# Vision tower on one core: another order of each engine's instructions, other PSUM banks, and banks of their own for the two ends

## The chip, the cores and the metric

The kernel runs on 1 core of one Trainium2 chip. The metric is the device time of one execution in microseconds; smaller is better. Of the kernel before there are three timed runs and one profiled execution. Everything below is float32.

## The reference, cut to what matters

Sixteen images of 64 channels and 56 x 56 pixels go through three stages. `_L0_tok_ref` gates 3 x 3 patches, `_L0_attn_ref` is linear attention with two RMS norms, `_L0_ffn_ref` is a mixture of six experts of which each token takes two. A class token is put in front of the pixels.

```python
# _L0_tok_ref: t is the unfolded input, 9 x 64 numbers for each pixel
h1 = relu(t @ W1 + b1);  s = sigmoid(h1 @ W2 + b2);  out = (t * s) @ W3 + b3
# _L0_attn_ref on layernorm(h)
q, k = elu(q) + 1, elu(k) + 1
kv = einsum('bnhd,bnhm->bhdm', k, v);  z = 1 / (q . sum(k) + eps)
h = x + (q . kv . z) @ w_out + b_out;  return h + rmsnorm(h, w_norm2)
# _L0_ffn_ref on layernorm(h)
expert_logits = softmax(relu(f @ router_w1 + rb1) @ router_w2 + rb2);  top_w, top_i = top_k(expert_logits, 2)
h1 = relu(f @ ew1 + eb1);  h2 = relu(h1 @ ew2 + eb2);  expert_out = h2 @ ew3 + eb3
combined = sum(sel * softmax(top_w))
```

## The kernel before

**Tiling.** Two images lie side by side, one on partitions 0 to 63, the other on 64 to 127. Each pair of images is cut into 7 chunks of 8 rows, 448 pixels; 8 pairs make 56 blocks. Block number 57 of the later stages is the class tokens (`CLS_T`), and block 0 of the attention's first half is them too.

**Stages.** The program has three pipelined parts, each working on another block at the same time:
- part one, block `s`: `w1(s, 0..4)` (matmuls at L368, L372), `hidden` (ScalarE, L971), `w2(s, 0..4)` (L431, L435), `gate_tanh` (L979), `gate_pixels` (VectorE, L1387, writes `gated`), `w3(s, 0..4)` (L449, L452), `unfold_out` (L986);
- part two, block `r`: `center_a` (L483), `tokens_a` (L460), `channels_u` (L467), `q_prod` (L516), `kv_prod` (L529), `kv_outer` (L551); then, six or seven steps later, since the attention needs the sum over a whole image, `attention(t)` (L582), `att_channels` (L467), `out_proj` (L620), `residual` (L1527), the norms on GpSimd and VectorE, `channels_y` (L467);
- part three, block `f`: `router` (L642), `logits` (L667), 21 small VectorE steps `gates_part(f, 0..20)`, `gates_channels` (L698), a round through DRAM (`save_gates`, `spread_gates`) that spreads the gates over the partitions, then `expert_h1(f, 0..2)` (L748), `expert_h2` (L787), `gate_hidden` (VectorE, L1705), `expert_out` (L812), `expert_bias` (L797), `result` (L1716), `out_tokens` (L834), `out_sum` (L1729), `store_out`.

`s`, `r` and the others are plain numbers in a list of calls: `w2(s, 0)` makes units 0 and 1, `w2(s, 1)` units 2 and 3, and so on; `w2(s, 4)` makes unit 8.

**Shapes on TensorE.** Matmuls come in four tilings of the array, which the trace shows as rows * columns: 128*64 (two images side by side in columns: w1, w3, expert_out, router, kv_outer), 64*128 or 64*112 (side by side in rows: w2, expert_h1, kv_prod, attention, out_proj, logits), 64*64 (four corners: center with `w1(s, 4)`, `q_prod` with `w2(s, 4)`, `expert_bias` with `w3(s, 4)`, expert_h2), and the transposes, which take the whole array.

**Order.** Nothing is scheduled at run time. Each engine has its own written list of calls: a start, a loop `for step in range(16, 52)` whose body is one round of the steady state, and an end. Within an engine everything runs in the order of the list; between engines semaphores order it. SyncE's list issues all DMAs, and a DMA whose condition is not met holds those behind it: a round is `store_out(step - 13); load_x(step); save_gates(step - 10); spread_gates(step - 10)`. `load_x(s)` fills one of two `x_tile` buffers and waits until block `s - 2` is through `w1` and `gate_pixels`.

**PSUM.** There are 8 banks, and every product has its bank in a table (`W2_B`, `H1_B`, ...). A product that is to write a bank waits until the last reader of what lay there is through; these are the waits `pe.wait_ge(...)` at the head of each function, and which semaphore they name follows from the tables and the order together. For instance `w2(s, 0)` writes banks 5 and 4 and `w2(s, 1)` banks 7 and 4, so `w2(s, 1)` waits for the second tanh of `w2(s, 0)`:

```python
if m == 1:
    if s == 1:
        pe.wait_ge(th_set, UNITS * (s - 1) + 2)
    elif 2 <= s <= 10:
        pe.wait_ge(th_set, UNITS * (s - 1) + 2)
        pe.wait_ge(h_set, s - 1)
```

## Time and profile before

| | us |
|---|---|
| timed runs, median of 3 (lowest, highest) | 1674.43 (1672.06, 1681.03) |
| the profiled execution, whole time | 1675.92 |
| its span, first to last instruction | 1674.1 |
| TensorE busy in it | 1577.1 (94%) |
| VectorE, ScalarE, GpSimd busy | 1311.7, 988.7, 780.2 |

The profile is of one execution. A row of a timeline has the start in us from the span's begin, the length, the engine, the line, the operation, what it writes and reads, the shape, and the count of instructions merged in it. A float32 matmul is two instructions, a transpose one. The length of a matmul row contains its way through the array, so that rows overlap; the distance from one start to the next tells what a group costs TensorE. In brackets stands the idle time of the engine before the row and who ended it.

### The profile page before, as it was taken

How to read it: one execution, taken by the hardware profiler on the slowest of the kernel's cores; microseconds unless marked ns; L12 is line 12 of the kernel's file. 1: busy time of each engine (PE TensorE's matmuls, PEld its weight loads, DVE VectorE, ACT ScalarE, POOL GpSimd, SP SyncE). 2: the span in 40 equal slices, each digit the busy share in tenths (PEclk: the TensorE clock that was granted, in tenths of full speed). 3: DMA queues.
4: the chain of work that ended last, by engine and by line, in shares of the span. 5: the costliest groups of instructions: out<-in, count | busy, mean ns of one | idle time of the engine just before them, and what ended most of it. 6: DMA issues, size and time to landing. Idle time of an engine off the chain costs nothing.

```text
span 1674.1 us, 37623 instructions
## 1 busy us (share of the span) xinstructions
PE 1577.1 (94%) x12481; PEld 738.5 (44%) x12481; DVE 1311.7 (78%) x3461; ACT 988.7 (59%) x2044; POOL 780.2 (47%) x574
## 2 busy tenths in 40 slices
PE   7999899999999999999999999999999999887776
PEld 2333444454444445444544444444444444333332
DVE  3455877888888888888888888888888788867764
ACT  3666566666666666665766666665656565533332
POOL 1212654545544454545445454545555454544440
PEclk9999999999999999999999999999999999988887
DMA  3212324243525344352534344352525342333242
GB/s 129 92 61 62 88 73 130 79 118 92 140 74 136 89 121 113 98 136 75 139 83 127 93 118 109 102 132 78 140 71 139 101 109 71 79 73 76 65 101 52
DMA packets 77181, 165.81 MB, mean 99 GB/s; under 512 B 6048, under 2 KB 62272, under 8 KB 76992
## 3 DMA queue, kind: packets, MB, share of 16 engines
q1 hardware_dynamic: 76992, 163.42, 36.7%
q8 instruction: 103, 1.69, 0.4%
q14 instruction: 86, 0.70, 0.1%
HBM read 149.34 MB, written 14.05 MB: 98 GB/s over the span
## 4 chain that ended last, share of the span: by engine, by line
PE 76%; DVE 8%; issue 8%; POOL 4%; ACT 3%; DMA 2%; DVEq 0%; SPq 0%; ACTq 0%; POOLq 0%
PE ps L431 10%; PE ps L449 8%; PE ps L368 8%; PE ps L748 7%; PE ps L787 7%; PE ps L812 6%; PE ps L467 4%; PE ps L582 3%; PE ps L620 3%; PE ps L483 3%; PE ps L529 3%; PE ps L516 2%; PE ps L797 2%; PE ps L698 2%; PE ps L642 2%
## 5 line engine op out<-in xcount | busy, mean ns | idle before, releaser
L1387 DVE SCALAR_TENSOR_TENSOR gated<-th,x_tile 128x448 f32<-128x448 f32 x504 | 314.6, 640 | 54.7 <-ACT th L979 50.5
L979 ACT ACTIVATE th<-ps,b_half 128x448 f32<-128x448 f32 x504 | 294.1, 640 | 41.9 <-PE ps L435 17.7
L1128 ACT ACTIVATE f<-ps,packed 128x448 f32<-128x448 f32 (+1 forms) x342 | 208.2, 633 | 75.4 <-PE ps L748 73.1
L1705 DVE SCALAR_TENSOR_TENSOR gh<-ps,eb_neg,gate_sp 128x448 f32<-128x448 f32 (+1 forms) x342 | 218.2, 667 | 33.6 <-PE ps L787 20.0
L431 PE MATMUL ps<-h,packed 64*128 64x448 f32 x896 | 210.4, 567 | 11.9 <-ACT th L979 7.2
L449 PE MATMUL ps<-gated,w_half 128*64 128x448 f32 x896 | 204.3, 553 | 2.2 <-DVE gated L1387 2.2
L368 PE MATMUL ps<-x_tile,packed 128*64 128x448 f32 x896 | 191.3, 548 | 7.2 <-DMA x_tile<-x_rows 7.0
L1282 POOL TENSOR_TENSOR hn_b<-xt_ring,rstd_ring 112x512 f32<-112x512 f32 x56 | 59.7, 1065 | 277.2 <-DVE h L1527 271.1
L812 PE MATMUL ps<-gh,packed 128*64 128x448 f32 (+1 forms) x684 | 166.5, 568 | 15.8 <-DVE gh L1705 15.1
L1259 POOL TENSOR_TENSOR rstd_b<-var_b,exponent 112x8 f32<-112x8 f32 (+1 forms) x57 | 93.0, 1631 | 177.3 <-DVE var_b L1582 177.1
L748 PE MATMUL ps<-y,packed 64*128 64x448 f32 (+1 forms) x684 | 170.3, 576 | 1.9 <-DVE g_logit L1622 1.0
L787 PE MATMUL ps<-f,packed 64*64 64x448 f32 (+1 forms) x1368 | 160.0, 564 | 11.1 <-ACT f L1128 9.6
L1259 POOL TENSOR_TENSOR rstd_u<-var_u,exponent 112x8 f32<-112x8 f32 (+1 forms) x57 | 96.3, 1690 | 148.3 <-DVE var_u L1410 144.2
L1315 POOL TENSOR_TENSOR v_b<-g_b,h 112x512 f32<-112x512 f32 (+1 forms) x57 | 74.0, 1298 | 100.2 <-DVE g_b L1552 100.2
L368 PEld LDWEIGHTS ps<-x_tile,packed 128*64 128x64 f32 x896 | 64.4, 138 | 115.0 <-issue 114.6
L1259 POOL TENSOR_TENSOR rms_b<-ms_b,exponent 112x8 f32<-112x8 f32 (+1 forms) x57 | 96.1, 1686 | 32.5 <-DVE ms_b L1543 31.9
L431 PEld LDWEIGHTS ps<-h,packed 64*128 64x128 f32 x896 | 73.7, 186 | 71.7 <-ACT h L971 29.7
L449 PEld LDWEIGHTS ps<-gated,w_half 128*64 128x64 f32 x896 | 53.2, 135 | 117.8 <-DVE gated L1387 44.8
L1259 POOL TENSOR_TENSOR rstd_ring<-var_h,exponent 112x8 f32<-112x8 f32 x56 | 95.0, 1697 | 19.9 <-DVE var_h L1419 19.9
L1076 ACT ACTIVATE sq_c<-w_b 112x512 f32<-112x512 f32 (+1 forms) x57 | 35.5, 623 | 97.6 <-POOL w_b L1331 97.6
L1729 DVE TENSOR_TENSOR out_t<-v_b,ps 112x512 f32<-112x512 f32 (+1 forms) x57 | 38.8, 680 | 68.5 <-PE ps L834 68.5
L787 PEld LDWEIGHTS ps<-f,packed 64*64 64x64 f32 x1368 | 45.2, 135 | 100.2 <-ACT f L1128 54.6
(142 smaller groups left out, 3110.7 us busy)
## 6 DMA issues: line engine op xcount, KB each, us to landing
gate_sp<-gates_d SPq DMA_DIRECT2D x112, 672.0 KB, 8.0
x_tile<-x_rows SPq DMA_DIRECT2D x56, 672.0 KB, 7.8
x_tile<-x_rows SPq DMA_DIRECT2D x56, 560.0 KB, 6.4
out<-out_t SPq DMA_DIRECT2D x56, 224.0 KB, 5.6
gates_d<-gates_c SPq DMA_DIRECT2D x112, 10.5 KB
packed<-pack SPq DMA_DIRECT2D x1, 748.0 KB, 9.4
packed<-pack SPq DMA_DIRECT2D x1, 448.0 KB, 5.9
packed<-pack SPq DMA_DIRECT2D x1, 365.0 KB, 3.0
```

The costliest lines, as they stand in the source:

```text
L368: pe.matmul(by_tile(bank(W1_B, p0=64 * img, p1=64 * img + 64)), cst("w1", m * C, (m + 1) * C), x_view(s, 2 * m + img), start=(m == 0), sto ...
L431: pe.matmul(bank(W2_B[m][img]), cst("w2", m * P, (m + 1) * P)[half(img)], h1[half(img), :], start=True, stop=True).then_inc(s_done, 1)
L449: pe.matmul(bank(W3_B, p0=64 * img, p1=64 * img + 64), w3_half[:, m * C:(m + 1) * C], gated[u % 4][:, :], start=(m == 0), stop=False).then ...
L748: pe.matmul(bank(H1_B[ep][img], n), cst("ew1", ep * P, (ep + 1) * P)[half(img)], y[f % 2][half(img), 0:n], start=True, stop=True).then_inc ...
L787: pe.matmul(ps[col, H2_B[ep][img], 0:n], cst("ew2", ep * C, (ep + 1) * C)[half(top)], f1[(2 * ep + img) % 4][half(top), 0:n], start=True, ...
L812: pe.matmul(bank(EO_B, n, 64 * img, 64 * img + 64), cst("ew3", j * C, (j + 1) * C), gh[j % 4][:, 0:n], start=(ep == 0), stop=False).then_i ...
L979: act.activation(th[(u + s) % 4][:, :], bank(W2L_B if u == UNITS - 1 else W2_B[m][u % 2]), ACT.Tanh, bias=b2_half[:, m:m + 1], scale=0.5). ...
L1128: act.activation(f1[j % 4][:, 0:n], bank(H1_B[j // 2][j % 2], n), ACT.Relu, bias=cst("eb1")[:, j // 2:j // 2 + 1]).then_inc(f1_set, 1)
L1259: return pool.tensor_tensor(dst[0:tw, 0:n], src[0:tw, 0:n], exponent[0:tw, 0:n], ALU.pow)
L1315: pool.tensor_tensor(v_b[t % V_SLOTS][0:tw, 0:nt * P], g_b[0:tw, 0:nt * P], h2[0:tw, 0:nt * P], ALU.add).then_inc(vb_set, 1)
L1387: dve.scalar_tensor_tensor(by_tile(gated[u % 4][:, :]), by_tile(th[(u + s) % 4][:, :]), 1.0, x_view(s, u), ALU.add, ALU.mult).then_inc(gat ...
L1705: dve.scalar_tensor_tensor(gh[j % 4][:, 0:n], bank(H2_B[j // 2][j % 2], n), eb2_neg[:, j:j + 1], gate_sp[f % 2][:, j % 2 * (E // 2) + j // ...
```

## The change

Instructions are neither added nor removed; the computation is the same. Two things differ.

1. **Banks.** Each entry of the tables becomes a pair, and a condition on the block's number picks one. For the parts that run early the switch is `EARLY = 8` (`s > EARLY`, `r > EARLY`), for the later ones `LATE = 46` (`t >= LATE`, `f >= LATE`, `g >= LATE`). So the start has one set of banks, the steady rounds another, and the end a third. With them go all waits for banks.
2. **The order** of the calls in the lists of all five engines: the start, the loop's body and the end. In the loop's body `store_out`, `out_tokens` and `out_sum` of a block come one round sooner (`step - 12` for `step - 13`).

The diff, cut to its core:

```diff
+EARLY, LATE = 8, 46
@@ the tables of banks
-        W2_B = ((5, 4), (7, 4), (6, 0), (2, 3))
-        XT_B = 1
-        U_B = 2
-        Q_B = 1
-        ATT_B = (2, 1)
-        GT_B = 3
-        H1_B = ((7, 0), (5, 1), (3, 0))
-        H2_B = ((6, 4), (5, 1), (3, 0))
+        W2_B = (((4, 0), (6, 1), (7, 3), (5, 1)), ((7, 0), (7, 4), (2, 3), (4, 1)))
+        XT_B = (5, 5)
+        U_B = (6, 7)
+        Q_B = (3, 4)
+        ATT_B = ((6, 2), (6, 2))
+        GT_B = (3, 3)
+        H1_B = (((2, 3), (5, 1), (7, 2)), ((7, 2), (5, 1), (2, 4)))
+        H2_B = (((2, 0), (6, 3), (7, 3)), ((2, 0), (6, 3), (6, 3)))
...
@@ SyncE
             for step in range(16, 52):
-                store_out(step - 13); load_x(step); save_gates(step - 10); spread_gates(step - 10)
+                spread_gates(step - 11); store_out(step - 12); load_x(step); save_gates(step - 10)
...
@@ w2, m == 1
-                    elif 2 <= s <= 10:
-                        pe.wait_ge(th_set, UNITS * (s - 1) + 2)
-                        pe.wait_ge(h_set, s - 1)
+                    elif 2 <= s <= 6 or s == 8:
+                        pe.wait_ge(v_set, 2 * (s - 2) + 2)
+                        pe.wait_ge(kf_set, 2 * (s - 2) + 2)
+                        pe.wait_ge(th_set, UNITS * (s - 2) + 8)
...
@@ TensorE, the steady rounds
-                w2(step - 1, 0); channels_y(step - 10); out_tokens(step - 13); att_channels(step - 9)
...
+                expert_h2(step - 12, 2); q_prod(step - 3); w2(step - 2, 4); expert_out(step - 12, 1)
...
```

**TensorE in a steady round.** From the second pair of `expert_h2` (L787, in after L897) over `channels_u` (L467, in after L509) on. `f_k` is a hidden tile of the experts, `u_tok` the normed tokens, `y` the experts' input, `u_a` the input of q, k and v, `x_tile` the pixels. Before:

```order
L787 MATMUL ps<-f_3,packed 64x448 x2
L467 MATMUL ps<-packed,u_tok 128x112 x4
L748 MATMUL ps<-y,packed 128x448 x2
L529 MATMUL ps<-wkv_n,u_a 112x128 x8
L516 MATMUL ps<-u_a,wq_n 64x448 x2
L435 MATMUL ps<-h,packed 64x448 x2
```

and now:

```order
L897 MATMUL ps<-f_3,packed 64x448 x2
L509 MATMUL ps<-packed,u_tok 128x112 x4
L491 MATMUL ps<-gated,w_half 64x448 x4
L851 MATMUL ps<-y,packed 128x448 x2
L587 MATMUL ps<-wkv_n,u_a 112x128 x8
L372 MATMUL ps<-x_tile,packed 64x448 x4
L924 MATMUL ps<-gh,packed 64x448 x2
```

`w3(s, 0)` and `w3(s, 1)` (L491) now stand between `channels_u` and `expert_h1`, where they stood ahead of `expert_h2`; and behind `kv_prod` (L529, now L587) come `w1` of the next block and `expert_out` (L924), while `q_prod` with `w2(s, 4)` comes behind them.

**TensorE in an early step.** The step s = 7, from `kv_outer` (L551, now L609) on; `xc_a` are the centred channels, `h` is the hidden tile of part one. Before:

```order
L431 MATMUL ps<-h,packed 128x448 x2
L460 MATMUL ps<-packed,xc_a 112x128 x4
L431 MATMUL ps<-h,packed 128x448 x6
L449 MATMUL ps<-gated,w_half 64x448 x4
L467 MATMUL ps<-packed,u_tok 128x112 x4
L449 MATMUL ps<-gated,w_half 64x448 x2
L529 MATMUL ps<-wkv_n,u_a 112x128 x8
```

and now:

```order
L609 MATMUL ps<-v_tok,k_tok 64x65 x8
L470 MATMUL ps<-h,packed 128x448 x4
L502 MATMUL ps<-packed,xc_a 112x128 x4
L372 MATMUL ps<-x_tile,packed 64x448 x4
L491 MATMUL ps<-gated,w_half 64x448 x2
L470 MATMUL ps<-h,packed 128x448 x4
L509 MATMUL ps<-packed,u_tok 128x112 x4
L491 MATMUL ps<-gated,w_half 64x448 x4
L563 MATMUL ps<-u_a,wq_n 64x448 x2
```

`w2(s, 1)` moved up to `w2(s, 0)` and ahead of `tokens_a` (L460, now L502); behind `tokens_a` come two groups of `w1` of the next block (L372) and `w3(s, 0)` ahead of `w2(s, 2)` and `w2(s, 3)`.

**TensorE near the end.** One block, with `gates_channels(51)` (L698, now L779) and `attention(53)` (L582, now L648) at its head and `router(52)` (L642, now L718) as its last row; `att` and `att_c` are the attention's result, `res` the sum of block and experts. Before:

```order
L582 MATMUL ps<-kv_m,q_ring 112x72 x8
L698 MATMUL ps<-packed,g_all 128x112 x4
L748 MATMUL ps<-y,packed 128x448 x2
L834 MATMUL ps<-packed,res 112x128 x4
L467 MATMUL ps<-packed,att 128x112 x4
L812 MATMUL ps<-gh,packed 64x448 x2
L620 MATMUL ps<-packed,att_c 112x64 x8
L812 MATMUL ps<-gh,packed 64x448 x2
L797 MATMUL ps<-gates_c,packed 64x448 x2
L748 MATMUL ps<-y,packed 128x448 x2
L467 MATMUL ps<-packed,y_tok 128x112 x4
L642 MATMUL ps<-y,packed 64x224 x2
```

and now:

```order
L779 MATMUL ps<-packed,g_all 128x112 x4
L851 MATMUL ps<-y,packed 128x448 x2
L648 MATMUL ps<-kv_m,q_ring 112x72 x8
L924 MATMUL ps<-gh,packed 64x448 x2
L907 MATMUL ps<-gates_c,packed 64x448 x2
L509 MATMUL ps<-packed,att 128x112 x4
L944 MATMUL ps<-packed,res 112x128 x4
L685 MATMUL ps<-packed,att_c 112x64 x8
L509 MATMUL ps<-packed,y_tok 128x112 x4
L718 MATMUL ps<-y,packed 64x224 x2
```

`attention` moved behind `gates_channels` and one `expert_h1` (L748, now L851); the second `expert_h1`, which stood between `out_proj` (L620, now L685) and `channels_y` (L467, now L509), is gone from there (it has moved ahead of `gates_channels`), and `expert_out` (L812, now L924) and `expert_bias` (L797, now L907) come ahead of `att_channels`.

## Rows read from the trace of the kernel before

**Rows 1.** The page: span, and busy time of each engine with its share.
```profile
span 1674.1 us, 37623 instructions
PE 1577.1 (94%) x12481; PEld 738.5 (44%) x12481; DVE 1311.7 (78%) x3461; ACT 988.7 (59%) x2044; POOL 780.2 (47%) x574
```

**Rows 2.** Busy time by stretch: window, its length, then PE, PEld, DVE, ACT, POOL.
```profile
0.00:152.00 152.00, 131.74 (x878) 50.84 (x882) 67.54 (x145) 85.94 (x178) 26.87 (x21) 1.00 0.26 90
152.00:340.00 188.00, 176.47 (x1428) 83.62 (x1430) 151.76 (x386) 115.73 (x237) 101.70 (x70) 1.00 0.32 86
340.00:1307.00 967.00, 960.48 (x7944) 465.12 (x7948) 828.08 (x2187) 626.79 (x1295) 490.58 (x359) 1.00 0.41 109
1307.00:1420.00 113.00, 110.34 (x881) 51.91 (x873) 89.82 (x238) 69.83 (x143) 58.84 (x41) 1.00 0.40 104
1420.00:1674.10 254.10, 198.04 (x1363) 86.96 (x1363) 174.51 (x507) 90.37 (x191) 102.22 (x84) 0.86 0.34 73
```

**Rows 3.** TensorE's timeline (start, length) at `w1(16, 4)` and at `w1(52, 4)`.
```profile
339.94 0.59 PE L372 MATMUL ps<-x_tile,packed 64*64 64x448 f32 x2
...
1306.79 0.59 PE L372 MATMUL ps<-x_tile,packed 64*64 64x448 f32 x2
```

**Rows 4.** TensorE's timeline inside one round of the steady loop.
```profile
608.00 1.02 PE L748 MATMUL ps<-y,packed 64*128 64x448 f32 x4
...
610.27 0.60 PE L834 MATMUL ps<-packed,res 128*112 128x128 f32 x4
...
623.90 0.97 PE L449 MATMUL ps<-gated,w_half 128*64 128x448 f32 x4
624.71 0.92 PE L812 MATMUL ps<-gh,packed 128*64 128x448 f32 x4
625.46 1.68 PE L368 MATMUL ps<-x_tile,packed 128*64 128x448 f32 x8
...
630.44 0.92 PE L812 MATMUL ps<-gh,packed 128*64 128x448 f32 x4
631.29 0.60 PE L698 MATMUL ps<-packed,g_all 112*128 112x112 f32 x4
...
634.61 1.02 PE L748 MATMUL ps<-y,packed 64*128 64x448 f32 x4
```

**Rows 5.** TensorE's timeline in an early step (s = 7), idle time and its releaser last.
```profile
115.92 0.59 PE L372 MATMUL ps<-x_tile,packed 64*64 64x448 f32 x2
...
117.72 1.02 PE L431 MATMUL ps<-h,packed 64*128 64x448 f32 x4 [0.22 <-ACT h L971]
...
119.98 2.53 PE L431 MATMUL ps<-h,packed 64*128 64x448 f32 x12 [0.67 <-ACT th L979]
...
124.44 0.57 PE L467 MATMUL ps<-packed,u_tok 112*128 112x112 f32 x4 [0.28 <-ACT th L979]
...
133.06 0.59 PE L372 MATMUL ps<-x_tile,packed 64*64 64x448 f32 x2
```

**Rows 6.** TensorE's timeline over one block of the end, idle time and releaser last.
```profile
1525.81 0.57 PE L667 MATMUL ps<-packed,rh 64*112 64x12 f32 x8 [0.55 <-ACT rh L1094]
...
1533.78 0.97 PE L812 MATMUL ps<-gh,packed 128*64 128x448 f32 x4 [3.22 <-DVE gh L1705]
...
1537.45 1.01 PE L698 MATMUL ps<-packed,g_all 112*128 112x112 f32 x4
...
1548.92 0.56 PE L667 MATMUL ps<-packed,rh 64*112 64x12 f32 x8 [0.55 <-ACT rh L1094]
```

**Rows 7.** The chain that ended last, in the same block: start, us, what.
```profile
1538.46 1.80 PE ps L748 x4
1540.26 1.03 PE ps L834 x4
```

**Rows 8.** SyncE's timeline: issue of one step's two loads of `x_tile`.
```profile
612.08 0.89 SPq L286 DMA_DIRECT2D x_tile<-x_rows  x2
```

**Rows 9.** DMA issues from 595 to 655 us: count, KB each, median us to landing.
```profile
x_tile<-x_rows SPq DMA_DIRECT2D x2, 672.0 KB, 8.4
```

More of the change, by code:

```diff
@@ L926, in _ @@
-            expert_h1(46, 2); expert_h2(46, 1); channels_u(55); expert_h2(46, 2); w3(56, 2); kv_prod(55)
-            expert_out(46, 0); q_prod(55); w2(56, 4); expert_out(46, 1); w3(56, 3); expert_out(46, 2)
-            expert_bias(46); w3(56, 4); attention(49); gates_channels(47); expert_h1(47, 0); out_tokens(45)
-            center_a(56); att_channels(49); tokens_a(56); out_proj(49); channels_y(48); expert_h1(47, 1)
-            kv_outer(55); router(48); logits(48); expert_h2(47, 0); expert_h2(47, 1); expert_h1(47, 2)
@@ new lines, in _ @@
+            kv_prod(11); expert_h1(2, 2); w1(13, 0); w1(13, 1); expert_out(2, 0); expert_h2(2, 2); q_prod(11)
+            w2(12, 4); expert_out(2, 1); w3(12, 3); expert_out(2, 2); kv_outer(11); expert_bias(2); w3(12, 4)
+            expert_h1(3, 0); w1(13, 2); w1(13, 3); center_a(12); w1(13, 4); gates_channels(3); out_tokens(2)
+            tokens_a(12); attention(5); w2(13, 0); channels_y(4); expert_h1(3, 1); w2(13, 1); att_channels(5)
+            router(4); out_proj(5); logits(4); w2(13, 2); w3(13, 0); w2(13, 3); w3(13, 1); channels_u(12)
@@ new lines, in _ @@
+            expert_h2(40, 2); q_prod(49); w2(50, 4); w3(50, 2); w3(50, 3); expert_out(40, 1); kv_outer(49)
+            expert_out(40, 2); gates_channels(41); expert_bias(40); w3(50, 4); expert_h1(41, 0); center_a(50)
+            w1(51, 4); expert_h1(41, 1); attention(43); w2(51, 0); channels_y(42); out_tokens(40); tokens_a(50)
+            att_channels(43); router(42); w2(51, 1); w2(51, 2); logits(42); out_proj(43); w2(51, 3)
+            expert_h2(41, 0); expert_h2(41, 1); channels_u(50); w3(51, 0); kv_prod(50); expert_h1(41, 2); w1(52, 0)
@@ new lines, in _ @@
+            w1(52, 1); expert_out(41, 0); expert_h2(41, 2); w3(51, 1); w3(51, 2); q_prod(50); w2(51, 4)
+            expert_out(41, 1); kv_outer(50); w1(52, 2); w1(52, 3); expert_out(41, 2); w3(51, 3); gates_channels(42)
+            expert_bias(41); w3(51, 4); expert_h1(42, 0); center_a(51); w1(52, 4); expert_h1(42, 1); attention(44)
+            channels_y(43); w2(52, 0); router(43); tokens_a(51); att_channels(44); w2(52, 1); out_tokens(41)
+            w2(52, 2); logits(43); out_proj(44); w2(52, 3); channels_u(51); expert_h2(42, 0); expert_h2(42, 1)
@@ new lines, in _ @@
+            expert_h1(47, 1); center_a(56); attention(49); channels_y(48); tokens_a(56); router(48)
+            att_channels(49); logits(48); out_proj(49); channels_u(56); out_tokens(46); kv_prod(56)
+            expert_h2(47, 0); kv_outer(56); expert_h2(47, 1); expert_h1(47, 2); expert_out(47, 0); expert_h2(47, 2)
+            expert_out(47, 1); attention(50); q_prod(56); gates_channels(48); expert_out(47, 2); expert_bias(47)
+            channels_y(49); att_channels(50); expert_h1(48, 0); out_proj(50); router(49); logits(49); out_tokens(47)
```

1589 lines of the change are left out of this document (842 added, 747 removed).

## The prediction

> **What bounds the kernel now.** I read the page first, then the busy time by stretch, then TensorE's timeline in one round of each stretch, since that tells what a group costs and what ended each wait. TensorE is busy 1577.1 of 1674.1 us, 94%; VectorE follows with 78% [rows 1]. The stretches differ, and so do their limits [rows 2]:
> - the early steps, to 152 us: TensorE idle 20.3 us, of which some 7 are the first load;
> - the filling, 152 to 340 us: idle 11.5 us;
> - the 36 steady rounds, 340 to 1307 us: busy 960.5 of 967.0 us. Here TensorE's own time is the bound, and only a denser order can gain;
> - the way out, 1307 to 1420 us: idle 2.7 us;
> - the end, from 1420 us: busy 198.0 of 254.1 us, at a granted clock of 0.86 of full speed. 56.1 us are idle, and TensorE works partly at the lower of its two clock levels, 1.2 instead of 2.4 GHz. This is the one stretch with much to win.
>
> The anchors are `w1(16, 4)` at 339.94 and `w1(52, 4)` at 1306.79 [rows 3]: 966.85 us for 36 rounds. A round without a wait takes 634.61 - 608.00 = 26.61 us [rows 4], so 36 of them 958.0, and 8.9 us are extra: the class tokens' products and the waits around them, one image end in every seven rounds, and small ones.
>
> **Part one: the steady rounds.** No group is added, so what can change is what a group costs among its neighbours, and the waits. In the middle of a run of one tiling a pair of products costs 625.46 - 624.71 = 0.75 us. The first group after a change of tiling costs 624.71 - 623.90 = 0.81, the last before one 631.29 - 630.44 = 0.85 [rows 4]. So a change of tiling costs 0.06 + 0.10 = 0.16 us. I counted them along the list: before there are 14 in a round, now 15. The one more is at `channels_u`: from it the order went straight to `expert_h1` (transposes to 64-row products); now `w3(s, 0)` and `w3(s, 1)` lie between (transposes to 128*64, then to 64-row). All else is the same kinds in other places. That is 36 x 0.16 = +5.8 us. Neighbours inside a run also change (`out_proj` between two `w2`, `attention` ahead of `w2`); what such a place is worth I bound by the same 0.1 us a round on either side, +-3.6 us over all.
>
> The Trainium skill says, in "TensorEngine Tiling (Array Packing)", section "Key Properties", that changing the tiling mode drains the engine. It speaks against this change, which has one more per round; by the rule a matmul form of another size in the same mode would cost nothing, and the rows' 0.16 us is the price of such a drain here, end and start together.
>
> Waits: laid end to end with those distances, the new round leaves each hand-over some time. `w2(s, 1)`'s two tanh, `gates_channels` to `expert_h1(f, 0)` (which now shares bank 3 with it) and `attention` to `att_channels` come within half a us of being late, but none is late. Before, `attention` shared bank 1 with `q_prod` and stood on the q of the newest block at each image end; now it does not. I give 1 us back for that, and take nothing for the rest. Steady rounds together: +5.8 - 1 = **+5 us**, with bounds 0 and +10.
>
> **Part two: the start.** An early step takes 133.06 - 115.92 = 17.14 us, and in it TensorE waits 0.22 us for `hidden`, 0.67 us for a tanh and 0.28 us for another [rows 5]. The second is the shared bank 4 of `w2(s, 0)` and `w2(s, 1)`, the third `U_B` = 2, a bank of `w2(s, 3)`. With the early tables (`W2_B` 4, 0 / 6, 1 / 7, 3 / 5, 1; `U_B` 6) both products can start at once, and `w1` of the next block fills the time until the tokens are normed. The first wait stays: `h1` has one buffer. That is 0.95 us in each of 7 steps, 6.6 us. What is late next is `x_tile`: `w1` of the next block now stands in the first third of the step, where it stood in the last; its load is released by the last `gate_pixels` of the block before. I count it as just in time. Of the 11.5 us idle in the filling [rows 2] I take a third, 3.8 us, as nearly every wait there is for a bank or for a product whose place is now another. Start together: 6.6 + 3.8 = **-10 us**; bounds 0 (the loads are late and eat it) and -18 (all the waits of both stretches but the first).
>
> **Part three: the end.** From one `logits` to the next takes 1548.92 - 1525.81 = 23.1 us [rows 6], and it is one chain: `logits` to `gates_channels` 11.6 us (21 dependent VectorE steps with `gate_hidden` between them), then 11.5 us over `att_channels`, `out_proj`, `residual`, `normed_b`, `channels_y` and `router` to the next `logits`. What leaves this half: the `expert_h1` between `out_proj` and `channels_y`, 0.9 us at the clock of the steady round (634.61 and 608.00 head such groups), and the place of `normed_b` behind `residual` in VectorE's list, one VectorE step of about as much, 0.7 us by my estimate. What enters: `attention`, which now stands behind `gates_channels` and one `expert_h1`, but ahead of what VectorE does next anyway; `expert_out` and `expert_bias` run while VectorE works on it. Besides, the groups shown ran at the lower clock: 1.80 us for an `expert_h1` and 1.03 for `out_tokens` [rows 7], about twice their steady 0.9 and 0.44, so 1.5 of the 11.5 us are the clock's, and may come again. Without the clock's share I lay the new half at 8.6 us against 10.0, and the old second type of block, which has no `normed_b` behind `residual`, gains the `expert_h1` alone. So about 1.5 us a block: x 9 blocks = **-14 us**. A second source points the same way: `expert_out` waits 3.22 us for `gate_hidden` in the block shown [rows 6]; now `expert_h1` of the next block and one pair of `expert_h2` lie in that gap. The bounds: +5 us, if the first half of the chain grows by what the second loses, and -35 us, if 4 us come out of each of 9 blocks.
>
> The way out (1307 to 1420 us) idles 2.7 us [rows 2]: 0.
>
> **The sum** against the profiled execution, 1675.9 us whole (1.8 us more than its span): 1675.9 - 10 + 5 - 14 = **1657 us**. The median of the timed runs, 1674.4, is 1.5 us lower, which changes nothing here. A measurement of this kernel can tell some 0.5%, 8 us, from no change.
>
> **The rivals.**
> - *The ends give nothing.* The banks were not what held the end but VectorE's chain of gates, 11.6 us of the 23.1 [rows 6], and the early steps fall back on the loads of `x_tile`. For it: VectorE is busy 174.5 of the last 254.1 us [rows 2], and the gates' steps themselves are unchanged. Against: over 56 us idle on TensorE. The start then gives 4, the steady rounds cost 5: 1675.9 - 4 + 5 = 1677 us. The same holds if the change only renames banks without undoing a wait that is last.
> - *Slower: `load_x` behind `store_out`.* In a steady round `load_x(step)` is issued behind `store_out(step - 13)`, at 612.08, 1.8 us after `out_tokens` begins at 610.27, and the second of its loads lands 0.4 + 8.4 us later, about 620.9 [rows 4, 8, 9]; `w1` begins at 625.46, 4.6 us later. The new round has `out_tokens(step - 12)` in that place, and `expert_h1(f, 1)`, `q_prod` with `w2(s, 4)`, a pair of `expert_h2`, a `w3` and an `expert_out`, 3.9 us together, no longer lie between it and `w1`. 0.7 us are left. If the gates' transfers make the load 1.5 us later than that, TensorE waits 0.8 us in each of 36 rounds, 29 us: 1657 + 29 + some 7 us that the end then lacks, 1693 us. It decides from a load that lands 0.7 us later; beyond 1.2 us the gain is gone. Against it: the gates' transfers now start a little further ahead of the load, since `expert_h1` stands between.
> - *The ends give twice as much.* The end 4 us a block by 9 blocks (-34 with what the clock gives back when TensorE idles less) and the rest as forecast: 1637 us.
>
> **How the numbers follow.** The forecast, 1657 us with a range of its own from 1645 to 1668, 0.58; the ends give nothing, 1677 us, 0.17; the load is late, 1693 us, 0.11; twice as much, 1637 us, 0.14. The range of 8 in 10 reaches down to 1638 and up to 1680: it leaves out the lower half of the last case and nearly all of the late load. Faster by over 0.5% (below 1666 us): 0.58 + 0.14, less 0.02 for the forecast's upper edge, 0.70. Within 0.5%: the first rival and that edge, 0.19. Slower: 0.11.
>
> **What would show it.** Steady rounds: the distance of two `w1(s, 4)` in the changed trace, 26.77 us where before it was 26.61, with the busy share unchanged; under 26.65 and my count of tilings or its price is wrong, and over 27.2 with `w1` waiting for a DMA the second rival holds. Start: `w1(9, 4)` near 145 us, where seven early steps of 16.2 us put it, and no wait for a tanh in front of `w2(s, 1)`. End: from `w1(52, 4)` to the last instruction 353 us where it was 367.3 us, 21 to 22 us from `logits` to `logits`, and a granted clock above 0.86. The forecast is wrong if the end keeps its 23 us a block, or if a wait that I laid as just in time, above all `gates_channels` to `expert_h1(f, 0)`, comes back in each round.

## The result, and the profile after

| | before | changed |
|---|---|---|
| median of the timed runs, us | 1674.43 (1671.8 to 1681.03, 5 runs) | 1662.48 (1659.49 to 1663.7, 5 runs) |
| the profiled execution: span, us | 1674.1 | 1661.9 |
| `w1(16, 4)` starts at | 339.94 | 324.72 |
| from there to `w1(52, 4)` | 966.85 | 968.34 |
| from there to the last instruction | 367.3 | 368.9 |

The ratio is 0.9921, with a 95% interval of 0.9901 to 0.9941: faster by 0.8%, 12 us. The forecast was 1657 us, in a range from 1638 to 1680. The sum came out 5 us from the median, but by luck, as its terms missed in opposite directions: the start gave 15 us instead of 10, the steady rounds cost 1.5 instead of 5, and the end gave nothing instead of 14.

The page of the changed kernel; it answers to [rows 1]:

```profile
span 1661.9 us, 37716 instructions
PE 1583.3 (95%) x12481; PEld 725.5 (44%) x12481; DVE 1348.5 (81%) x3461; ACT 982.7 (59%) x2044; POOL 788.1 (47%) x574
```

Busy time by stretch, cut at the same places of the program as [rows 2] (window, its length, PE, PEld, DVE, ACT, POOL, then the granted clock of TensorE, the busy share of the DMA engines and GB/s):

```profile
0.00:141.00 141.00, 129.46 (x854) 50.67 (x858) 65.67 (x140) 85.75 (x178) 26.06 (x20) 1.00 0.27 98
141.00:325.00 184.00, 177.48 (x1436) 81.49 (x1440) 151.19 (x393) 115.57 (x238) 98.08 (x69) 1.00 0.32 89
325.00:1293.00 968.00, 965.70 (x7968) 460.70 (x7960) 869.54 (x2192) 622.24 (x1296) 502.51 (x361) 1.00 0.41 109
1293.00:1407.00 114.00, 111.04 (x890) 50.61 (x892) 91.97 (x242) 70.16 (x145) 59.67 (x42) 1.00 0.39 103
1407.00:1662.00 255.00, 199.67 (x1347) 82.05 (x1339) 170.10 (x495) 88.99 (x189) 101.77 (x83) 0.86 0.33 72
```

TensorE's idle time before `w1(9, 4)` fell from 20.3 to 11.5 us and in the filling from 11.5 to 6.5. In the end it is 55.3 us where it was 56.1, and the granted clock is 0.86 in both.

**The start.** TensorE's timeline in the step s = 7, which answers to [rows 5] (start, length; in brackets the idle time before and its releaser):

```profile
108.78 0.59 PE L376 MATMUL ps<-x_tile,packed 64*64 64x448 f32 x2
...
110.59 1.77 PE L470 MATMUL ps<-h,packed 64*128 64x448 f32 x8 [0.22 <-ACT h L1081]
112.29 0.65 PE L502 MATMUL ps<-packed,xc_a 128*112 128x128 f32 x4
112.94 1.73 PE L372 MATMUL ps<-x_tile,packed 128*64 128x448 f32 x8
...
124.69 0.59 PE L376 MATMUL ps<-x_tile,packed 64*64 64x448 f32 x2
```

The step takes 124.69 - 108.78 = 15.91 us where it took 17.14, and of its three waits only the one for `hidden` is left.

**The steady rounds.** One round of the loop, from one `expert_h1(f, 0)` to the next, which answers to [rows 4]:

```profile
592.34 1.02 PE L851 MATMUL ps<-y,packed 64*128 64x448 f32 x4
...
594.21 1.02 PE L851 MATMUL ps<-y,packed 64*128 64x448 f32 x4
595.07 0.92 PE L648 MATMUL ps<-kv_m,q_ring 64*112 64x72 f32 x16
595.82 0.97 PE L470 MATMUL ps<-h,packed 64*128 64x448 f32 x4
596.71 0.60 PE L509 MATMUL ps<-packed,y_tok 112*128 112x112 f32 x4
...
608.38 1.73 PE L372 MATMUL ps<-x_tile,packed 128*64 128x448 f32 x8
...
619.03 1.02 PE L851 MATMUL ps<-y,packed 64*128 64x448 f32 x4
```

A round takes 619.03 - 592.34 = 26.69 us, 0.08 more than before; 23 of the 36 rounds are within 0.01 us of it. The load of `x_tile` is issued at 598.96, and its second half lands 0.45 + 8.1 us later, at 607.5:

```profile
598.96 0.89 SPq L287 DMA_DIRECT2D x_tile<-x_rows  x2
```

`w1` begins at 608.38. The margin is 0.9 us, about the 0.7 us of the second rival. It is as much in the median of the rounds, but not in each: in two rounds under 0.1 us are left, and in one of them TensorE waits:

```profile
1118.49 1.35 PE L372 MATMUL ps<-x_tile,packed 128*64 128x448 f32 x6 [0.31 <-DMA x_tile<-x_rows]
```

In the kernel before, the least margin is 3.8 us.

The other waits went down. Between the two anchors TensorE idles 6.5 us before and 2.3 now. Before, 2.8 us of it stood in front of the class token's products, at each image end, and 2.1 in front of `gates_channels`; one of the former:

```profile
901.72 0.29 PE L576 MATMUL ps<-cls_q,kv_m 64*64 64x1 f32 x4 [0.67 <-DVE q_ring L1438]
```

That the distance from `w1(16, 4)` to `w1(52, 4)` grows by 1.5 us all the same has two reasons: 36 rounds of 0.07 us more, 2.5 us, and one `attention`, one `gates_channels` and one set of the class token's products more, which in the new order lie between the anchors (7,968 instead of 7,940 matmul instructions), by my estimate 2 us. With the 4.2 us of waits off, 1.2 us are left that I can't place.

**The end.** One block of it, from `logits(51)` over `gates_channels(51)` to `logits(52)`; it answers to [rows 6]:

```profile
1509.11 0.52 PE L750 MATMUL ps<-packed,rh 64*112 64x12 f32 x8
...
1522.52 0.60 PE L779 MATMUL ps<-packed,g_all 112*128 112x112 f32 x4
...
1531.89 0.56 PE L750 MATMUL ps<-packed,rh 64*112 64x12 f32 x8 [0.55 <-ACT rh L1204]
```

The second half, from `gates_channels` to `logits`, takes 9.4 us where it took 11.5. The first half takes 13.4 us where it took 11.6. What fills it is on VectorE, whose timeline in that half has two waits (1.23 and 1.10 us) that stand between the 21 gate steps:

```profile
1509.35 0.69 DVE L1637 TENSOR_TENSOR h<-hn_b,ps 112x512 f32<-112x512 f32 x1 [1.61 <-PE ps L685]
1509.95 0.20 DVE L1732 TENSOR_TENSOR g_logit<-ps,packed 112x48 f32<-112x48 f32 x1
...
1514.38 0.69 DVE L1662 TENSOR_TENSOR g_b<-g_b,rms_b 112x512 f32<-112x512 f32 x1 [1.23 <-POOL rms_b L1368]
...
1520.72 1.27 DVE L1815 SCALAR_TENSOR_TENSOR gh<-ps,eb_neg,gate_sp 128x448 f32<-128x448 f32 x2 [1.10 <-PE ps L897]
```

`residual(52)` (L1637) now runs right ahead of the gates of block 51, where before it ran 3.6 us ahead of `logits(51)`. So `rms_normed(52)` (L1662), which stands between two gate steps in VectorE's list, finds GpSimd not ready, and the rest of the gates waits behind it. The rows show the waits and the order; no run moved `residual` back, so that it is this that lengthens the half is read from them and not shown.

The same over the eight blocks from `logits(48)` to `logits(56)`, by the starts of these groups in both traces:

| | before | changed |
|---|---|---|
| eight first halves, `logits` to `gates_channels` | 103.4 | 112.0 |
| VectorE's waits between the gate steps in them | 7.3 | 15.5 |
| VectorE busy in them, all its work | 84.1 | 87.8 |
| eight second halves, `gates_channels` to `logits` | 81.9 | 69.6 |
| `logits(56)` to the last instruction | 33.1 | 42.0 |

The second halves gave 12.3 us, 1.5 a block, which is what the prediction laid out. 8.6 us of it went into the first halves. And the last two blocks, which then have more of their experts still to do (179 matmul instructions behind the start of `logits(56)` instead of 139), take 8.9 us more. `logits(56)` is 21.1 us earlier than before, but `expert_out(56, 2)` only 13.0 us and the last instruction 12.2.

These are one trace each, and the end varies. In the nine traces below and above that have the changed kernel's calls there unchanged (all but `dve_less`, `pe_less`, `warm` and `tail_opt`), the eight first halves take 108.6 to 113.9 us, the second ones 69.1 to 71.1, and from `w1(56, 4)` to the last instruction it is 252.0 to 258.1 us. Differences of a few us in the end have to be read against that; of the kernel before there is one trace.

### The profile page after: what moved, and what is told of

Same layout as the page of the kernel before. It is cut to its first block and busy times, and to the rows that moved or that the text cites. A ratio compares the mean times of both kernels' runs of the same rounds, so it can differ in the third digit from the quotient of the medians.

```text
span 1661.9 us, 37716 instructions
## 1 busy us (share of the span) xinstructions
PE 1583.3 (95%) x12481; PEld 725.5 (44%) x12481; DVE 1348.5 (81%) x3461; ACT 982.7 (59%) x2044; POOL 788.1 (47%) x574
## 5 line engine op out<-in xcount | busy, mean ns | idle before, releaser
L1497 DVE SCALAR_TENSOR_TENSOR gated<-th,x_tile 128x448 f32<-128x448 f32 x504 | 320.4, 654 | 45.3 <-ACT th L1089 28.0
L1238 ACT ACTIVATE f<-ps,packed 128x448 f32<-128x448 f32 (+1 forms) x342 | 199.1, 634 | 84.5 <-PE ps L851 81.9
L1815 DVE SCALAR_TENSOR_TENSOR gh<-ps,eb_neg,gate_sp 128x448 f32<-128x448 f32 (+1 forms) x342 | 219.0, 668 | 21.9 <-PE ps L897 17.6
L470 PE MATMUL ps<-h,packed 64*128 64x448 f32 x896 | 218.6, 572 | 3.4 <-ACT h L1081 2.2
L491 PE MATMUL ps<-gated,w_half 128*64 128x448 f32 x896 | 201.1, 548 | 0.5 <-DVE gated L1497 0.5
L372 PE MATMUL ps<-x_tile,packed 128*64 128x448 f32 x896 | 193.3, 553 | 7.3 <-DMA x_tile<-x_rows 7.3
L851 PE MATMUL ps<-y,packed 64*128 64x448 f32 (+1 forms) x684 | 182.6, 612 | 13.9 <-DVE gh L1815 11.2
L897 PE MATMUL ps<-f,packed 64*64 64x448 f32 (+1 forms) x1368 | 163.0, 573 | 12.7 <-ACT f L1238 9.7
L924 PE MATMUL ps<-gh,packed 128*64 128x448 f32 (+1 forms) x684 | 164.5, 560 | 2.9 <-DVE gh L1815 2.5
L1152 ACT ACTIVATE ek<-ps 112x256 f32<-112x256 f32 (+1 forms) x114 | 38.1, 379 | 125.6 <-PE ps L587 125.6
L851 PEld LDWEIGHTS ps<-y,packed 64*128 64x128 f32 x684 | 54.6, 195 | 126.7 <-issue 78.1
L372 PEld LDWEIGHTS ps<-x_tile,packed 128*64 128x64 f32 x896 | 59.3, 137 | 102.8 <-issue 96.7
L1409 POOL TENSOR_TENSOR g_b<-h,packed 112x512 f32<-112x512 f32 (+1 forms) x57 | 75.3, 1321 | 41.6 <-DVE h L1637 41.6
L1137 ACT ACTIVATE eq<-ps 128x448 f32<-128x448 f32 (+1 forms) x57 | 30.6, 536 | 106.0 <-PE ps L563 106.0
L897 PEld LDWEIGHTS ps<-f,packed 64*64 64x64 f32 x1368 | 41.6, 136 | 114.4 <-issue 84.9
L1229 ACT ACTIVATE gates_c<-ps 128x448 f32<-128x448 f32 (+1 forms) x57 | 30.8, 540 | 96.1 <-PE ps L779 95.9
```

The source lines that it names most:

```text
L372: pe.matmul(by_tile(bank(W1_B[s > EARLY], p0=64 * img, p1=64 * img + 64)), cst("w1", m * C, (m + 1) * C), x_view(s, 2 * m + img), start=(m ...
L470: pe.matmul(bank(W2_B[s > EARLY][m][img]), cst("w2", m * P, (m + 1) * P)[half(img)], h1[half(img), :], start=True, stop=True).then_inc(s_d ...
L491: pe.matmul(bank(W3_B[s > EARLY], p0=64 * img, p1=64 * img + 64), w3_half[:, m * C:(m + 1) * C], gated[u % 4][:, :], start=(m == 0), stop= ...
L851: pe.matmul(bank(H1_B[f >= LATE][ep][img], n), cst("ew1", ep * P, (ep + 1) * P)[half(img)], y[f % 2][half(img), 0:n], start=True, stop=Tru ...
L897: pe.matmul(ps[col, H2_B[f >= LATE][ep][img], 0:n], cst("ew2", ep * C, (ep + 1) * C)[half(top)], f1[(2 * ep + img) % 4][half(top), 0:n], s ...
L924: pe.matmul(bank(EO_B[f >= LATE], n, 64 * img, 64 * img + 64), cst("ew3", j * C, (j + 1) * C), gh[j % 4][:, 0:n], start=(ep == 0), stop=Fa ...
```

## The experiments

All kernels below are the two kernels put together in another way: lists of calls, tables of banks, and the waits for banks that follow from both. The ratio of each is to the kernel before, run on the same chip. The first block's loads land up to 2 us earlier or later from run to run (`w1(1, 4)` starts at 12.4 to 15.0 us), so I compare distances between two groups of a trace where I can.

**1. `old_start_16` and `old_start_9`: the start undone.** Which part of the start gives the 15 us?

```diff
@@ all engines: the order and the banks
-  as changed
+  as before up to w1(9, 4) (old_start_9) or w1(16, 4) (old_start_16), then as changed
```

> As old_start_16, but the old order and banks reach only to w1(9, 4) (151.9 us before, 140.9 us in the changed kernel). If the first eight steps alone carry 11 of the 15 us, this comes out at 1662.5 + 11 = 1673.5 us and keeps the 4 us of the filling. If the filling gains only because it starts better fed, its 4 us go too: 1677 us.

> All engines keep the order and the banks of the kernel before up to the point where w1(16, 4) starts; from there on they follow the changed kernel (one out_tokens at the seam takes its old bank). If the start is where the changed kernel gains (w1(16, 4) at 324.7 us instead of 339.9), this one has w1(16, 4) near 340 us and the whole is 1662.5 + 15 = 1677 us, no faster than before. If instead the start only shifts work that is made up for later (the end waits for VectorE anyway), it stays near 1665 us.

`old_start_9` took 1675.33 us, ratio 0.9997 (0.9984 to 1.0009): as slow as before, 12.9 us over the changed kernel. `w1(9, 4)` is at 152.6 us and `w1(16, 4)` at 335.8, 11.0 later than in the changed kernel. So the first eight steps alone carry 11 of the 15 us, and the filling's 4 us are its own: they stay. `old_start_16` took 1689.36 us, ratio 1.0075 (1.0055 to 1.0096), 12 us more than expected. The seam is to blame: `w1(17, 4)` comes 24.7 us later than in the changed kernel, of which the undone start explains 15.2 and the later first load 1.2; the other 8.3 are the seam's. TensorE waits for a product of the class token:

```profile
346.42 1.02 PE L1413 MATMUL ps<-y,packed 64*128 64x448 f32 x4 [3.21 <-DVE cls_att L2548]
...
349.45 1.87 PE L1413 MATMUL ps<-y,packed 64*128 64x448 f32 x4 [0.75 <-ACT h L1778]
```

Behind the wait the granted clock is at its lower level from 347.9 to 354.7 us, and the second row shows it: 1.87 us where the first has 1.02 for as many. The run excludes that the start is made up for later, since nothing came back, but its sum is not a price of the filling.

**2. `banks_only` and `share4`: banks or order?** The prediction put the start's gain down to two shared banks.

```diff
@@ banks_only: old_start_9, and for the first eight steps
-        W2_B = ((5, 4), (7, 4), (6, 0), (2, 3));  U_B = 2   # and the others as before
+        W2_B = ((4, 0), (6, 1), (7, 3), (5, 1));  U_B = 6   # and the others as changed
@@ share4: the changed kernel, and for the first eight steps
-        W2_B = ((4, 0), (6, 1), (7, 3), (5, 1))
+        W2_B = ((4, 0), (4, 1), (7, 3), (5, 1))
```

> As old_start_9 (order of the kernel before up to w1(9, 4), then the changed kernel), but the first eight steps use the changed kernel's early banks: banks alone. The prediction put the start's gain down to the banks, 0.95 us a step for the shared bank 4 and for U_B. If so, seven steps lose 6.6 us against old_start_9: w1(9, 4) near 146 us instead of 152.6, whole 1669 us. If the order does it (w1 of the next block in the time until the tokens are normed), w1(9, 4) stays at 151 to 153 us and the whole at 1675.

> The changed kernel with one bank changed: in the first eight steps w2(s, 1) writes banks 4 and 1 instead of 6 and 1, so that it shares bank 4 with w2(s, 0), as in the kernel before. The prediction put 0.67 us a step on this sharing: w1(9, 4) at 140.9 + 5 = 146 us, the whole at 1667. If the shared bank cost nothing by itself (with the old order, the new banks changed nothing), w1(9, 4) stays at 141 to 142 us. If in the denser order each step has less to hide it, it costs 1.5 us a step: 152 us, the whole 1673.

`banks_only` took 1672.91 us, ratio 1.0001 (0.9988 to 1.0013), and `w1(9, 4)` is at 153.4 us: in the old order these banks are worth nothing (from `w1(2, 4)` on 124.5 us, with `old_start_9` 123.2). One of its steps on TensorE:

```profile
118.83 1.02 PE L1222 MATMUL ps<-h,packed 64*128 64x448 f32 x4 [0.31 <-ACT h L1780]
...
120.36 1.77 PE L1222 MATMUL ps<-h,packed 64*128 64x448 f32 x8
123.18 1.02 PE L1222 MATMUL ps<-h,packed 64*128 64x448 f32 x4 [1.04 <-ACT th L1788]
```

`w2(s, 1)` and `w2(s, 2)` (the x8) now start without a wait, but `w2(s, 3)` behind them waits 1.04 us. The new table has a shared bank of its own: bank 1 is in (6, 1) for `w2(s, 1)` and in (5, 1) for `w2(s, 3)`. Together 1.35 us of waits, where [rows 5] has 1.17. In the new order `w1` of the next block and `w3(s, 0)` stand between the two, and the tanh is done by then.

`share4` took 1680.82 us, ratio 1.0025 (1.0007 to 1.0043), and from `w1(2, 4)` to `w1(9, 4)` 125.3 us instead of 113.1: 12.2 us for seven steps, 1.7 a step, for this one shared bank. (The profiled execution is 17.6 us over the changed kernel's; of the rest 3.2 lie ahead of `w1(2, 4)`, 1.8 of them by a later first load, and 1.9 in the end.) Its step s = 7:

```profile
122.24 1.02 PE L1217 MATMUL ps<-h,packed 64*128 64x448 f32 x4 [0.31 <-ACT h L1775]
124.48 1.02 PE L1217 MATMUL ps<-h,packed 64*128 64x448 f32 x4 [1.21 <-ACT th L1783]
...
128.31 0.97 PE L1234 MATMUL ps<-gated,w_half 128*64 128x448 f32 x4 [0.57 <-ACT th L1783]
```

`w2(s, 1)` waits 1.21 us for the second tanh, and since its own products come later, the tanh's and `w3(s, 0)` come later too (0.57 us). So the start's gain needs both halves of the change: these banks only move the wait in the old order, and the new order waits without them. Whether other banks, with none shared between neighbours, would help the old order stays open; no run has that. The order needs the banks in another way too: with `W1_B` and `W2L_B` both 5, as before, `w1(s + 1, 0)` would open its sum in the bank that `w2(s, 4)` is still to write, so that it can't stand ahead of it at all.

**3. `tiling_plus1`: the price of a change of tiling.**

```diff
@@ TensorE, the steady rounds
-                w2(step - 1, 3); expert_h2(step - 11, 0); expert_h2(step - 11, 1); channels_u(step - 2)
+                w2(step - 1, 3); expert_h2(step - 11, 0); channels_u(step - 2); expert_h2(step - 11, 1)
```

> The changed kernel, but in the 36 steady rounds channels_u stands between the first and the second pair of expert_h2 instead of behind both: one change of tiling more a round (transposes between two runs of 64*64), 16 instead of 15, and nothing else moved. By the price in the prediction, 0.16 us, the round goes from 26.68 to 26.84 us and the whole from 1662.5 to 1668. By what the change itself showed (one more change of tiling, 0.07 us a round) it is 26.75 us and 1665. If channels_u is early for its tokens there, a wait shows in front of it, which has to be taken off.

The round takes 26.847 us (median of 34) instead of 26.685: +0.162. The place itself:

```profile
634.55 0.98 PE L1425 MATMUL ps<-f,packed 64*64 64x448 f32 x8
635.47 0.60 PE L1255 MATMUL ps<-packed,u_tok 112*128 112x112 f32 x4
636.00 0.98 PE L1425 MATMUL ps<-f,packed 64*64 64x448 f32 x8
636.91 1.72 PE L1237 MATMUL ps<-gated,w_half 128*64 128x448 f32 x8
```

The first pair of `expert_h2` costs 635.47 - 634.55 = 0.92 us instead of 0.80, the second 0.91 instead of 0.86, `channels_u` 0.53 as before. There is no wait in front of it. So 0.16 us is right for a change of tiling, end and start together, and the 0.07 us that the change itself showed is the sum of two things: +0.16 for its one change more, and -0.09 for neighbours inside runs, nearly all of it at one place, `attention` between `expert_h1(f, 1)` and `w2(s, 0)`, where `expert_h1` stood next to `w2`: `w2(s, 0)` costs 0.90 us there instead of 0.95, and the `expert_h1` ahead 0.86 instead of 0.89. The whole took 1670.99 us, ratio 0.9972 (0.9956 to 0.9988); from `w1(16, 4)` to `w1(52, 4)` it is 973.3 us instead of 968.3, so 5.0 of the 8.5 us lie in the rounds. 2.3 of the others are there by `w1(2, 4)`.

**4. `new_end`: the new end on the old start.**

```diff
@@ all engines
-  the end as before
+  from w1(52, 4) on order and banks as changed
```

> The kernel before up to the start of w1(52, 4), then order and banks of the changed kernel: the new end alone. The forecast had it 14 us faster, that is 1674.4 - 14 = 1660 us. By the changed trace (way out and end 368.8 us instead of 367.3) it gives nothing: 1674 to 1677 us, with the half from gates_channels to the next logits shorter by 1.5 us a block and the half from logits to gates_channels longer by 1.1.

1689.85 us, ratio 1.0086 (1.0065 to 1.0107). The seam costs: `w1(52, 4)` is at 1314.6 us where before it is 1306.8, with waits of 1.94 us for the gates and 0.72 for their copy ahead of it, and the lower clock for 3.4 us behind them. Behind the seam, from `w1(53, 4)` to the last instruction, it takes 341.8 us, before 337.8, changed 340.3. In the nine traces with this end it is 338.0 to 343.1. The new end gives nothing on the old start either; the two are 2.5 and 4 us slower from there than the one trace of the kernel before.

**5. `dve_less` and `pe_less`: what bounds a block of the end?**

```diff
@@ dve_less: gate_hidden; pe_less: expert_h1, expert_h2, expert_out, expert_bias
                 n = nt * tw
+                if 48 <= f < CLS_T:
+                    n = TILE
```

> The changed kernel, but in blocks 48 to 56 gate_hidden works on 112 of its 448 columns: VectorE has 6 x 0.5 = 3 us a block less to do, and the rest of the hidden tile is stale. If VectorE's work inside the half from logits to gates_channels is what that half costs, the distance from logits to logits falls by 2 to 3 us a block from 22.7 us, the end by 15 to 25 us: 1640 to 1647 us. If the half is a chain of waits on other engines, or TensorE bounds it, under 1 us a block: 1655 us or more.

> The changed kernel, but in blocks 48 to 56 expert_h1, expert_h2, expert_out and expert_bias run on 112 of their 448 columns: TensorE has some 12 groups of 0.8 us, less three quarters, that is 6 to 7 us a block less at the steady price, and the relu of ScalarE keeps its length. If TensorE with its share of half clock bounds the end, logits to logits falls by 3 us a block or more and the end by 25 us or more. If VectorE's chain bounds it, as the prediction says, the end gets 0 to 10 us shorter, from the groups that stand in the chain (expert_h2 ahead of gate_hidden).

`dve_less` took 1655.64 us, ratio 0.9887 (0.9868 to 0.9905), 6.8 us less than the changed kernel; `logits(48)` to `logits(56)` 175.0 us instead of 181.6, and from `w1(56, 4)` to the last instruction 245.0, below all nine traces with the full work. It leaves out three quarters of `gate_hidden`'s columns in these blocks: a row takes 0.32 us instead of 0.67, so that VectorE has 2.1 us a block less, and not the 3 us expected. 0.8 of them come back. `pe_less` leaves out three quarters of the columns of four of the experts' groups and took 1667.08 us, ratio 0.9957 (0.9943 to 0.9972), 5 us over the changed kernel. From `w1(56, 4)` to the last instruction it is 257.4 us, inside the 252.0 to 258.1 of the full work: that it is slower its trace can't tell, but less work for TensorE gained nothing. Busy time from 1500 to 1580 us (PE, PEld, DVE, ACT, POOL, granted clock, DMA share, GB/s), the changed kernel, then `pe_less`:

```profile
1500.00:1580.00 80.00, 62.08 (x432) 26.14 (x428) 56.43 (x154) 26.35 (x52) 38.93 (x32) 0.89 0.38 82
```

```profile
1500.00:1580.00 80.00, 54.71 (x408) 38.70 (x404) 52.48 (x151) 24.32 (x48) 34.85 (x28) 0.52 0.32 71
```

The granted clock is 0.52 instead of 0.89: TensorE ran almost wholly at the lower level, 1.2 GHz, with less work to do. The groups of the chain whose columns stayed, `out_proj`, `gates_channels` and `router` among them, took 1.4 to 1.8 times as long (`out_proj` 9.8 us of busy time from 1480 to 1640 us instead of 6.0, `gates_channels` 8.0 instead of 5.6, `router` 7.1 instead of 4.4), and so what the others saved was given back: the eight first halves take 101.6 us instead of 112.0, the second ones, which hold few of the experts' groups, 83.8 instead of 69.6. I read it as a chain over all units, on which each link's time counts for a part, and which neither VectorE nor TensorE bounds alone.

**6. `warm`: more work for TensorE.** The reverse of `pe_less`.

```diff
+            def warm(b, f, n):
+                if 48 <= f < CLS_T:
+                    for _ in range(n):
+                        pe.matmul(ps[0:64, b, 0:256], ident[:, 0:64], packed[:, 0:256], start=True, stop=True)
@@ router: 2, logits: 1, expert_h2(f, 1): 2, between the wait for the bank and the wait for the data
```

> The changed kernel with work added for TensorE alone: in blocks 48 to 56 it multiplies constants into the bank that it already holds, 256 columns each, while it waits: two ahead of the wait of router, one ahead of that of logits, two ahead of that of expert_h2(f, 1), 45 in all. They are overwritten. pe_less, which took work off TensorE there, showed a granted clock of 0.53 where the changed kernel had 0.87, and was slower by 4.6 us. If the clock follows what TensorE does, it rises above 0.9 in the end (0.83 to 0.87) and the chain's groups get shorter: 1650 to 1660 us. If the clock stays, the added work costs what of it lies beyond the waits, up to 45 x 0.45 = 20 us: 1665 to 1680 us.

```profile
1500.00:1580.00 80.00, 66.54 (x476) 30.08 (x472) 57.19 (x160) 27.38 (x55) 39.22 (x32) 1.00 0.35 75
```

The granted clock is 1.00 in that stretch instead of 0.89, and 0.93 from 1406 to 1660 us instead of 0.87. The time is that of the changed kernel: 1663.01 us, ratio 0.993 (0.9911 to 0.995). From `logits(51)` to `logits(56)` it is 107.2 us instead of 110.8 (107.5 to 112.5 in the nine traces without the added products), from `w1(56, 4)` to `logits(51)` 106.7 instead of 102.4 (101.3 to 103.5). So what the higher clock may have given behind `logits(51)` is gone ahead of it.

**7. `fewer_waits`: what do met waits cost?** Counted over the calls of its list, the change gives TensorE 236 more waits than the kernel before; 93 of them are instructions of their own in the profile, 37,716 instead of 37,623.

```diff
@@ TensorE: only the waits that no other wait implies
-  4,158 waits
+  2,742 waits
```

> The changed kernel with the same order and banks, but without some 1,340 of TensorE's 4,000 waits: those that another wait of the same or an earlier instruction already implies. If waits that are long met cost nothing, the whole stays at 1662.5 us, the round at 26.68. If each takes TensorE's queue some 20 ns in the open, the round falls by 0.4 us and the whole by 15 to 25.

1664.95 us, ratio 0.9943 (0.9922 to 0.9963), and 968.1 us from `w1(16, 4)` to `w1(52, 4)` instead of 968.3. These are 1,416 fewer, and they are worth nothing: what was taken out, waits that were met, cost TensorE 0.2 us at the most in the 36 rounds.

**8. `tail_opt`: an end from a model.**

```diff
@@ all engines, behind w1(56, 4)
-  order and banks as changed
+  order and banks from a search in a model of both traces' durations
```

> The changed kernel, but from w1(56, 4) on the calls of all five engines stand in another order with other banks, found by moving single calls in a model that takes the durations from the two traces. What it moves most: out of the half from logits to gates_channels what VectorE can do later, and logits(57) with its chain ahead. If the end was a matter of order after all, it gives 10 us: 1652 us, logits(57) near 1625. If each block's chain is fixed by the units' own times, only the last two blocks change: 1657 us or more.

1686.78 us, ratio 1.0073 (1.0053 to 1.0094): 24 us slower than the changed kernel, where 10 us less were expected if the order could help. From `w1(56, 4)` to the last instruction 276.3 us instead of 255.2. Part of it the timeline of VectorE shows: the first `gate_hidden` of a block now stands at once behind the gates' transfer, and waits for it:

```profile
1481.45 0.68 DVE L2741 SCALAR_TENSOR_TENSOR gh<-ps,eb_neg,gate_sp 128x448 f32<-128x448 f32 x1 [1.63 <-DMA gate_sp<-gates_d]
...
1503.33 0.68 DVE L2741 SCALAR_TENSOR_TENSOR gh<-ps,eb_neg,gate_sp 128x448 f32<-128x448 f32 x1 [1.13 <-DMA gate_sp<-gates_d]
...
1572.92 0.68 DVE L2741 SCALAR_TENSOR_TENSOR gh<-ps,eb_neg,gate_sp 128x448 f32<-128x448 f32 x1 [0.99 <-DMA gate_sp<-gates_d]
```

From the issue of that transfer to `gate_hidden` it is 9.0 us at the least in this run, while the median from issue to landing is 7.6 in this stretch and the longest 8.8. These three waits are 3.8 us. The rest of the 21 us I can't name.

**9. `steady_opt`: a round from a model.** The same model, now for the steady rounds, where it gives the changed kernel's round within 0.01 us.

```diff
@@ TensorE, the steady rounds
+  kv_prod ahead of expert_h1(f, 2), w3(s, 1) behind it
+  expert_h2(f, 2), q_prod and w2(s, 4) between the pairs of w1; w1(step, 3) behind kv_outer
@@ banks of the steady rounds
-        W2_B[0] = (7, 0); W2L_B = 2; RT_B = 3; H1_B = ((2, 3), (5, 1), (7, 2)); H2_B[2] = (7, 3)
+        W2_B[0] = (3, 0); W2L_B = 7; RT_B = 2; H1_B = ((1, 2), (7, 5), (7, 2)); H2_B[2] = (3, 2)
@@ ScalarE, VectorE
+  lists searched along with it
```

> The changed kernel with another steady body and five banks changed in the steady rounds (kv_prod ahead of expert_h1(f, 2), w3(s, 1) behind it, expert_h2(f, 2) and q_prod between two pairs of w1; w2(s, 0) on 3, 0; w2(s, 4) on 7; router on 2; the experts' banks), found in a model that gives the changed kernel's rounds within 0.01 us: 26.685 in the middle, 26.82 in the mean, since the rounds at an image end take 27.5. There is the same number of changes of tiling, 15, so a round in the middle should stay at 26.68; the gain can only be the image ends' waits, 0.13 us a round in the mean: w1(16, 4) to w1(52, 4) 963.5 us instead of 968.3, the whole 1657.5 us instead of 1662.5, which would be the fastest of all. If the model fails here as it failed for the end (tail_opt), a new wait stands in every round: more than 975 us.

1687.63 us, ratio 1.0079 (1.006 to 1.0099): 25 us slower than the changed kernel. From `w1(16, 4)` at 326.4 to `w1(52, 4)` at 1317.4 it is 991.0 us, so it is the model that failed: the round takes 27.42 us (median) instead of 26.685, and the 36 rounds together 22.7 of the 25 us. One place of the round on TensorE:

```profile
658.36 0.97 PE L1229 MATMUL ps<-h,packed 64*128 64x448 f32 x4
659.54 0.57 PE L1264 MATMUL ps<-packed,y_tok 112*128 112x112 f32 x4 [0.22 <-ACT xc_a L1815]
```

`w2(s, 0)` takes 659.54 - 658.36 = 1.18 us to the next group, where in the changed kernel it takes 0.90, and 0.22 of it are a wait for ScalarE's copy of the centred channels. ScalarE's timeline there:

```profile
657.81 1.16 ACT L1949 ACTIVATE f<-ps,packed 128x448 f32<-128x448 f32 x2 [0.18 <-PE ps L1422]
658.85 0.54 ACT L1815 ACTIVATE xc_a<-ps 128x448 f32<-128x448 f32 x1
```

The searched list puts that copy behind the second pair of relu (`f`, x2), where in the changed kernel it comes before them; nothing in the round makes up for it. This one and `w2(s, 2)` (1.09 instead of 0.84 us) are 0.53 of the 0.73 us; `out_proj` (0.81 instead of 0.74) and several places of 0.05 to 0.1 are the rest. My reading of 8 and 9, argued and not shown: a search in a model of exact durations leaves its hand-overs no slack, so that one that is a few tenths late moves all that follows. No kernel that I ran keeps all of the computation and beats the changed one.

## Why the prediction was right or wrong

**The start: right in kind, wrong in cause and size.** "0.95 us in each of 7 steps, 6.6 us" measured 11.0 to `w1(9, 4)`, 9.7 of them from `w1(2, 4)` on. The third of the idle time in the filling, 3.8 us, measured 4.2; it was a share taken without working out a wait, and that it fits is luck. The waits that I named are gone, as the step shows. But it was not the bank alone: with `banks_only` the wait moves to `w2(s, 3)`, by the new table's own shared bank 1, which I had not looked for. The step that failed is the one from "the shared bank 4 of `w2(s, 0)` and `w2(s, 1)`" to "both products can start at once", with the whole wait booked as won. The order does it, with `w1` of the next block where TensorE would wait, and the bank lets it: put back under the new order it costs 1.7 us a step. That also is why the term was too small: it counted the waits that a row shows in brackets (1.17 us of a step of 17.14), and the step s = 7 lost 1.23 us, and the first ones more (3.7 us by `w1(3, 4)`).

**The steady rounds: right in price, wrong in two sizes.** +5 was forecast, +1.5 measured. The price of a change of tiling, 0.16 us, stands (`tiling_plus1`: 0.162), and so does the count of one more. That price agrees with the rule of the Trainium skill ("TensorEngine Tiling (Array Packing)", section "Key Properties") that changing the tiling mode drains the engine. That by it another form in the same mode costs nothing, as the prediction had it, does not stand here. It is what I had bounded at 0.1 us a round and then taken at zero, and it was -0.09, so that a round grew by 0.07 us and not 0.16: it had been forecast at 26.77 us and is 26.69. The other mis-sized term is the waits. I gave 1 us back for them and they gave 4.2: 2.8 at the image ends, where the mechanism was the one named, and the rest in places that I had taken at nothing, above all `gates_channels`. And the two anchors do not enclose the same work in both kernels, about 2 us more in the changed one, which I had not counted. These partly cancel: 2.5 - 4.2 + 2 + the 1.2 that I can't place.

**The end: wrong.** -14 was forecast, +1.5 measured (366.5 to 371.7 us from `w1(52, 4)` to the last instruction in the nine traces with this end, before 367.3), and the granted clock stayed at 0.86. The second half of a block became 1.5 us shorter, as worked out. The step that failed is that `attention` enters "ahead of what VectorE does next anyway". By the rows it does not lie beside other work: with `attention` moved back, `out_proj` and `residual` of the next block come some 4 us later against the gates, and the norm that follows `residual` stands among the gate steps in VectorE's list. The first half grew by 1.1 us a block. The cause of that growth is read from the rows, not shown by a run. That was the bound of +5 in the prediction ("if the first half of the chain grows by what the second loses"); I had taken the value near the other end. And the sum over nine blocks of a distance between `logits` said nothing of the last two blocks, where the work that was put behind has still to be done: 8.9 us.

**The rivals.** The first ("the ends give nothing") held for the end and not for the start: the start gave 15 where it had 4. The late load of `x_tile` came in one round only, by 0.31 us; in the median 0.9 us were to spare, in the closest rounds under 0.1. So that rival was near. The way out idles 3 us, as before.

## What to carry to other kernels

A stall that a profile puts down to a shared buffer is worth something only if nothing else comes due at the same time: change the buffer alone before you count it. Where work moves from one half of a cycle to the other, follow every engine's list through both halves, since a late operation among a chain's small steps in an engine's list delays the whole chain; and measure a pipeline's tail at its last product, not at an early stage, which can run ahead for free.
